# A training pass with half of its steps done once per pair of tiles, and its backward part one slot later

## The diff under test

The prediction, the error ET with its sum, the value products, the output product wo, and the copies OT, SW and SWB are done once per segment with 256 columns (the first of the two tiles alone in the memory segment), not once per tile. PT, HT, OT, ET and SWB become twice as wide, or get a second place; HH gets three places and U two. pv moves to the even slot, wo, pred and v to the odd one, v ahead of pred. The backward pass (dh, er, dw1, dw2, dz, db1) of a tile runs in slot `s + 2` instead of `s + 1`, and phase B has one slot more at its end. The diff, cut to its core:

```diff
-    E1 = sb("E1", [P, TILES])
-    PT = sb("PT", [P, NB, P])
-    OT = sb("OT", [P, P])
-    SW, SWB = sb("SW", [P, 2, T]), sb("SWB", [P, 2, P])
-    TH, HH = sb("TH", [P, HID]), sb("HH", [P, 2, HID])
-    HT = sb("HT", [P, NC, P])
-    ET, ER = sb("ET", [P, 2, P]), sb("ER", [P, 2, P])
-    U, DZ = sb("U", [P, HID]), sb("DZ", [P, 2, HID])
+    E1 = sb("E1", [P, N])
+    PT = sb("PT", [P, 2, NB, P])
+    OT = sb("OT", [P, T])
+    SW, SWB = sb("SW", [P, 2, T]), sb("SWB", [P, T])
+    TH, HH = sb("TH", [P, HID]), sb("HH", [P, 3, HID])
+    HT = sb("HT", [P, NC, T])
+    ET, ER = sb("ET", [P, 2, T]), sb("ER", [P, 2, P])
+    U, DZ = sb("U", [P, 2, HID]), sb("DZ", [P, 2, HID])
...
-    psWO, psER = psM[:, 0:P], psM[:, P:2 * P]
-    psPred, psPV = psZ[:, 0:P], psD[:, 0:P]
+    psWO, psER = psM[:, 0:T], psM[:, T:T + P]
+    psPred, psPV = psZ[:, 0:T], psD[:, 0:T]
...
-        for s in range(-4, TILES + 1):
+        for s in range(-4, TILES + 2):
             yield from slot(s)
             yield s
 
...
+    def tiles_of(b):
+        return [i for i in (2 * b, 2 * b + 1) if tile(i)]
+
+    def width(b):
+        return P * len(tiles_of(b))
...
         def dh(i):
-            wait_t(pe, "et", i)
+            b, t = i // 2, i % 2
+            wait_s(pe, "et", b)
             if i == 0:
                 pe.wait_ge(S["etw"], 1)
-            wait_t(pe, "ot", i + 1)
-            nc.tensor.matmul(psD[:], ET[:, i % 2, :], w2[:], start=True, stop=True).then_inc(S["dh_ps"], 1)
+            wait_t(pe, "dz", i - 1)
+            wait_s(pe, "ot", b + t)
+            nc.tensor.matmul(psD[:], ET[:, b % 2, t * P:(t + 1) * P], w2[:], start=True, stop=True).then_inc(S["dh_ps"], 1)
 
         def z1(i):
             b, t = i // 2, i % 2
             wait_s(pe, "zT", b)
-            wait_t(pe, "et", i - 1)
+            if t == 0:
+                wait_s(pe, "et", b - 1)
+            else:
+                wait_t(pe, "h2", i - 1)
             if b == 0:
                 pe.wait_ge(A["mixed"], 2 * B - 2)
                 nc.tensor.matmul(psZ[:], XT0[:, PM:PM + P], w1_t[:], start=True, stop=False)
...
         def er(i):
-            passed(i + 1)
-            wait_t(pe, "et", i)
-            nc.tensor.transpose(psER, ET[:, i % 2, :], ident[:]).then_inc(S["er_ps"], 1)
+            b, t = i // 2, i % 2
+            passed(i + 2)
+            wait_s(pe, "et", b)
+            nc.tensor.transpose(psER, ET[:, b % 2, t * P:(t + 1) * P], ident[:]).then_inc(S["er_ps"], 1)
 
...
-        def pred(i):
-            wait_t(pe, "hT", i)
-            wait_t(pe, "h2", i)
+        def pred(b):
+            wait_t(pe, "hT", 2 * b + 1)
+            wait_t(pe, "h2", 2 * b + 1)
             for n in range(NC):
-                mm = nc.tensor.matmul(psPred, w2_t[:, n, :], HT[:, n, :], start=(n == 0), stop=(n == NC - 1), skip_group_check=True)
+                mm = nc.tensor.matmul(psPred[:, 0:width(b)], w2_t[:, n, :], HT[:, n, 0:width(b)], start=(n == 0), stop=(n == NC - 1), skip_group_check=True)
             mm.then_inc(S["pred_ps"], 1)
 
...
@@ -1460,23 +1472,24 @@
             if b == 0:
                 pe.wait_ge(S["folded"], 2)
             wait_s(pe, "v", b - 1)
-            wait_t(pe, "sw", 2 * b - 4)
-            wait_t(pe, "er", 2 * b - 5)
+            wait_t(pe, "er", 2 * b - 6)
             for t in range(NT):
                 mm = nc.tensor.transpose(psM[:, t * P:(t + 1) * P], Z[:, b % UN, t, :], ident[:])
             mm.then_inc(S["zT_ps"], 1)
 
-        def pv(i):
-            b, t = i // 2, i % 2
-            wait_t(pe, "pt", i)
+        def pv(b):
+            wait_t(pe, "pt", 2 * b + 1)
             wait_s(pe, "v", b)
-            wait_t(pe, "dz", i - 2)
-            if i == 0:
+            wait_t(pe, "dz", 2 * b - 2)
+            if b == 0:
                 pe.wait_ge(A["ot"], 2 * B)
-            for blk in range(2):
-                for h in range(H2):
-                    mm = nc.tensor.matmul(psD[HD2 * h:HD2 * h + HD2, PM * blk:PM * blk + PM], V[:, b % 2, 2 * t + blk, HD2 * h:HD2 * h + HD2],
-                                          PT[:, 2 * (h // 2) + blk, PM * (h % 2):PM * (h % 2) + PM], start=True, stop=True, skip_group_check=True)
+            for i in tiles_of(b):
+                t = i % 2
+                for blk in range(2):
+                    for h in range(H2):
+                        at = t * P + PM * blk
+                        mm = nc.tensor.matmul(psD[HD2 * h:HD2 * h + HD2, at:at + PM], V[:, b % 2, 2 * t + blk, HD2 * h:HD2 * h + HD2],
+                                              PT[:, t, 2 * (h // 2) + blk, PM * (h % 2):PM * (h % 2) + PM], start=True, stop=True, skip_group_check=True)
             mm.then_inc(S["pv_ps"], 1)
 
...
         def v(b):
             wait_s(pe, "k", b)
             wait_s(pe, "q", b)
-            wait_t(pe, "sw", 2 * b - 3)
-            wait_t(pe, "er", 2 * b - 4)
+            wait_s(pe, "sw", b - 2)
+            wait_t(pe, "er", 2 * b - 5)
             for n in range(NT):
                 if b == 0:
...
-        def wo(i):
-            passed(i)
-            wait_t(pe, "ot", i)
-            nc.tensor.matmul(psWO, wo_t[:], OT[:], start=True, stop=True, skip_group_check=True).then_inc(S["wo_ps"], 1)
+        def wo(b):
+            passed(2 * b + 1)
+            wait_s(pe, "ot", b)
+            nc.tensor.matmul(psWO[:, 0:width(b)], wo_t[:], OT[:, 0:width(b)], start=True, stop=True, skip_group_check=True).then_inc(S["wo_ps"], 1)
 
         def slot(s):
-            if tile(s - 1):
-                dh(s - 1)
+            odd, b = s % 2 == 1, s // 2
+            if tile(s - 2):
+                dh(s - 2)
             if tile(s):
                 z1(s)
             if tile(s + 1):
                 pt(s + 1)
             if s == 0:
                 yield
-            if tile(s - 1):
-                er(s - 1)
-            if tile(s):
-                wo(s)
-            if tile(s - 1):
-                dw1(s - 1)
+            if tile(s - 2):
+                er(s - 2)
+            if odd and seg(b):
+                wo(b)
+            if tile(s - 2):
+                dw1(s - 2)
             yield
             if tile(s):
                 hT(s)
-            if tile(s - 1):
-                dw2(s - 1)
+            if tile(s - 2):
+                dw2(s - 2)
             if s % 2 == 0 and seg((s + 4) // 2):
                 zT((s + 4) // 2)
-            if tile(s):
-                pred(s)
-            if tile(s + 1):
-                pv(s + 1)
+            if not odd and seg(b):
+                pv(b)
+            if odd and seg((s + 3) // 2):
+                v((s + 3) // 2)
+            if odd and seg(b):
+                pred(b)
             if s % 2 == 0 and seg((s + 4) // 2):
                 qk((s + 4) // 2)
             if s % 2 == 1 and seg((s + 3) // 2):
                 scores((s + 3) // 2)
-                v((s + 3) // 2)
 
         yield from steps(slot)
 
...
-        def sw(i):
-            b, t = i // 2, i % 2
-            wait_t(act, "wo_ps", i)
+        def sw(b):
+            wait_s(act, "wo_ps", b)
             wait_dma(act, sw_out, b - 2)
-            wait_t(act, "swb", i - 4)
-            nc.scalar.activation(SW[:, b % 2, t * P:(t + 1) * P], psWO, ACT.Copy).then_inc(S["sw"], 1)
+            wait_s(act, "swb", b - 2)
+            nc.scalar.activation(SW[:, b % 2, 0:width(b)], psWO[:, 0:width(b)], ACT.Copy).then_inc(S["sw"], 1)
 
...
         def er(i):
             wait_t(act, "er_ps", i)
-            if tile(i + 1):
-                wait_t(act, "wo_ps", i + 1)
+            if i % 2 == 1 and seg((i + 1) // 2):
+                wait_s(act, "wo_ps", (i + 1) // 2)
             wait_t(act, "dw2_ps", i - 2)
             nc.scalar.activation(ER[:, i % 2, :], psER, ACT.Copy).then_inc(S["er"], 1)
 
         def hT(i):
             wait_t(act, "hT_ps", i)
-            wait_t(act, "pred_ps", i - 1)
-            nc.scalar.activation(HT[:].rearrange("p c t -> p (c t)"), psR[:], ACT.Copy).then_inc(S["hT"], 1)
+            b, t = i // 2, i % 2
+            wait_s(act, "pred_ps", b - 1)
+            nc.scalar.activation(HT[:, :, t * P:(t + 1) * P], psR[:].rearrange("p (c t) -> p c t", c=NC), ACT.Copy).then_inc(S["hT"], 1)
 
         def exps(i, half):
             b, t = i // 2, i % 2
@@ -1613,10 +1628,10 @@
 
         def pt(i):
             wait_t(act, "pt_ps", i)
-            wait_t(act, "pv_ps", i - 1)
+            wait_s(act, "pv_ps", i // 2 - 1)
             if i == 0:
                 act.wait_ge(A["pv_ps"], NG * B)
-            nc.scalar.activation(PT[:].rearrange("p n q -> p (n q)"), psR[:], ACT.Copy).then_inc(S["pt"], 1)
+            nc.scalar.activation(PT[:, i % 2, :, :].rearrange("p n q -> p (n q)"), psR[:], ACT.Copy).then_inc(S["pt"], 1)
 
...
-        def ot(i):
-            wait_t(act, "pv_ps", i)
-            wait_t(act, "wo_ps", i - 1)
-            nc.scalar.activation(OT[:], psPV, ACT.Copy).then_inc(S["ot"], 1)
+        def ot(b):
+            wait_s(act, "pv_ps", b)
```

(61 more changed lines are left out.)

## The program it belongs to

```python
def _swa(x_in, wq, wk, wv, wo):          # 4 heads of 32, window 64, plus 64 memory tokens
    ...
    attn = jax.nn.softmax(logits, axis=-1)
    out = jnp.einsum('bhqk,bhkd->bhqd', attn, v)
    return out @ wo.T
def _mlp(w1, b1, w2, b2, x):             # 128 -> 512 -> 128
    return jax.nn.silu(x @ w1.T + b1) @ w2.T + b2
...
out_swa = _swa(x_in, wq, wk, wv, wo)
def loss_fn(params):
    pred = _mlp(*params, k_flat)
    return 0.5 * jnp.sum((pred - v_flat) ** 2)
grads = jax.grad(loss_fn)((w1, b1, w2, b2))
upd = jax.tree_util.tree_map(lambda p, g: (1.0 - alpha) * p - theta * g, (w1, b1, w2, b2), grads)
out_mem = _mlp(*upd, k_flat).reshape(x_in.shape)
```

## The kernel as it stood

| what | value |
|---|---|
| time, median of 3 | 1333.78 us |
| profiled execution, its time and its span | 1335.17 us, 1333.4 us |
| TensorE busy, share of the span | 1282.6 us, 96% |
| VectorE, ScalarE, GpSimd busy | 81%, 65%, 38% |
| granted TensorE clock, mean | 0.993 |
| dw2 of two even slots, start (one segment apart) | 799.96 and 814.99 us |
| odd slot: pred starts, pv starts | 815.85, 816.92 us |
| odd slot: mask product, scores, v start | 802.26, 802.49, 803.47 us |
| odd slot: dh starts | 804.02 us |

### Profiler output for the unedited kernel

How to read it: one execution, slowest core, us unless ns; L and a number is a source line. 1 busy time by engine, 2 the same in 40 slices (tenths; PEclk the granted TensorE clock), 3 DMA queues, 4 the chain that set the end, 5 groups by cost and what they waited for, 6 DMA issues and landing times.

```text
span 1333.4 us, 32474 instructions
## 1 busy us (share of the span) xinstructions
PE 1282.6 (96%) x10587; PEld 845.6 (63%) x10587; DVE 1079.7 (81%) x2310; ACT 868.4 (65%) x2184; POOL 507.4 (38%) x816
## 2 busy tenths in 40 slices
PE   6889999999999999988999999999999998999996
PEld 5545555555555555545666666666666665888885
DVE  4789999999999999866788878787888875777775
ACT  2268888888888888875555655566655653656563
POOL 4546666666666677532111111111111100333332
PEclk9999999999999999999999999999999999999998
DMA  2322222222233332200100010000000001223231
GB/s 56 101 84 81 83 81 82 81 79 81 85 90 103 106 88 83 78 27 17 37 29 25 30 50 30 28 25 30 29 29 25 21 13 44 81 84 92 84 89 31
DMA packets 102107, 79.67 MB, mean 60 GB/s; under 512 B 13797, under 2 KB 95270, under 8 KB 101942
## 3 DMA queue, kind: packets, MB, share of 16 engines
q1 hardware_dynamic: 100964, 77.05, 20.1%
q10 hardware_dynamic: 978, 0.54, 0.2%
HBM read 49.76 MB, written 27.79 MB: 58 GB/s over the span
## 4 chain that ended last, share of the span: by engine, by line
PE 49%; issue 1%; DVE 1%; ACT 1%; POOL 0%; POOLq 0%; DVEq 0%; ACTq 0%
PE b_psZ L1455 4%; PE b_psD L1376 4%; PE b_psZ L1387 4%; PE b_g L1439 4%; PE d_psH L1986 4%; PE b_g L1426 4%; PE d_psO L1995 4%; PE b_psM L1488 2%; PE b_psR L1432 2%; PE b_psL L1417 2%; PE b_psR L1448 2%; PE b_psD L1478 2%; PE b_psM L1500 1%; PE d_psV L2027 1%; PE b_psM L1508 1%
## 5 line engine op out<-in xcount | busy, mean ns | idle before, releaser
L835 DVE TENSOR_REDUCE a_MX<-a_psS 128x4 f32<-128x1024 f32 x248 | 303.2, 1223 | 37.3 <-PE a_psS L322 34.6
L632 ACT ACTIVATE a_PT<-a_psE 128x1024 f32<-128x1024 f32 x252 | 259.9, 1031 | 83.6 <-PE a_psE L339 83.5
L1852 POOL TENSOR_TENSOR b_SWB<-b_b2col,b_SW 128x128 f32<-128x128 f32 x65 | 38.7, 595 | 356.2 <-ACT b_SW L1571 356.2
L355 PE MATMUL a_psV<-a_PT,a_VX 128*32 128x256 f32 x2048 | 137.0, 385 | 0.6 <-ACT a_PT L632 0.6
L1590 ACT ACTIVATE b_TH<-b_psZ 128x512 f32<-128x512 f32 x65 | 38.8, 597 | 128.2 <-PE b_psZ L1387 124.4
L322 PE MATMUL a_psS<-a_KS,a_QS 48*128 48x256 f16 x992 | 97.3, 274 | 10.4 <-DVE a_MX L835 9.5
L339 PE MATMUL a_psE<-a_QS,a_KS 50*128 50x256 bf16 x1008 | 97.4, 270 | 3.3 <-ACT a_PT L632 3.2
L1610 ACT ACTIVATE b_PR<-b_psL,b_mx 128x128 f32<-128x128 f32 x260 | 92.9, 368 | 1.0
L355 PEld LDWEIGHTS a_psV<-a_PT,a_VX 128*32 128x32 f32 x2048 | 53.4, 109 | 51.4 <-issue 28.5
L1738 DVE SCALAR_TENSOR_TENSOR b_HH<-b_TH,b_psZ 128x512 f32<-128x512 f32 x65 | 44.8, 689 | 44.1 <-ACT b_TH L1590 44.0
L322 PEld LDWEIGHTS a_psS<-a_KS,a_QS 48*128 48x128 bf16 x992 | 28.6, 94 | 79.1 <-DVE a_MX L835 45.9
(11 more groups left out here) (305 smaller groups left out, 3339.5 us busy)
## 6 DMA issues: line engine op xcount, KB each, us to landing
a_KS<-kparts SPq DMA_DIRECT2D x63, 192.0 KB
a_QS<-qparts SPq DMA_DIRECT2D x126, 96.0 KB
qparts<-a_QP SPq DMA_DIRECT2D x64, 96.0 KB, 2.2
a_X<-x_in SPq DMA_DIRECT2D x32, 128.0 KB, 2.3
kparts<-a_KP SPq DMA_DIRECT2D x64, 64.0 KB, 2.1
x<-a_X SPq DMA_DIRECT2D x32, 128.0 KB, 1.8
b_X<-x SPq DMA_DIRECT2D x32, 128.0 KB, 2.1
zT<-b_XT SPq DMA_DIRECT2D x32, 128.0 KB, 1.8
```

Source lines behind the costliest of these rows:

```text
L355: mm = nc.tensor.matmul(psV[32 * h:32 * h + 32, 0:T], VX[:, b % UV, kt, at:at + 32], PT[:, gg, kt, h, :], start=(gg == 0 and kt == 0), sto ...
L632: nc.scalar.activation(PT[:, g % 2, :, h:h + 2, :].rearrange("q k s t -> q s k t"), shifted_banks(b, p), ACT.Exp).then_inc(S["exp"], 1)
L835: nc.vector.reduce_max(MX[:, b % 2, :].rearrange("q (s n) -> q s n", s=2)[:, :, 2 * p:2 * p + 2], score_banks(b, p)[:], AX.X).then_inc(S[" ...
```

## Measured

Run time went up by 0.87%.

The changed kernel takes 1346.57 us (median of 4 runs, 1344.58 to 1348.98), the kernel before 1333.82 us on the same chip: 12.75 us slower, ratio 1.0087 with a 95% interval of 1.0070 to 1.0104. Executions of one kernel differ with TensorE's granted clock: the kernel before took 1332.92 us at a mean of 0.994 and 1338.84 at 0.988. At the same mean clock of 0.994, two of the changed kernel took 1344.58 and 1344.74 us and six of the kernel before, measured beside the experiments, 1332.92 to 1333.57: about 11.5 us slower.

The account below looks back on a forecast made before the run. TensorE was taken to bound the second phase: 15.03 - 0.3 + 0.6 = about 15.3 us a segment, 0.25 x 28 = 7 us more, the closing slot about offset by the tail's seams. Forecast 1340 us, range 1327 to 1348.

Parts of the forecast that it names:

- The terms of the steady stretch: Second phase, steady segments: 15.03 - 0.3 + 0.6 = about 15.3 us each, 0.25 x 28 = 7 us more.
- dh cannot start sooner: Even slot: dh waits for OT's 256-column copy, starting about 5.1 to 5.2 us after z1's end; before, 5.46.
- the even slot gets 0.3 us shorter: Even slot: loses a prediction of 0.98 and an output product of 0.22 us, but shortens only 0.3 us.
- the odd one 0.6 us longer: Odd slot: takes 1.72 + 0.43 + 0.43 for 1.07 + 0.36 + 0.55 + 0.22 us, plus two seams of 0.1.
- the waits for HH and OT: Even slot: hT's load waits about 0.2 us for HH; the next dh must wait for OT's copy, 0.38 us.
- The wide prediction: Odd slot: one prediction of 256 columns should take 1.72 us, against 0.98 and 1.07 for the two before.
- the two seams of 0.1 us: Odd slot: two seams of 0.1 us, counted in its 0.6 us of added length.
- The step that failed: Phase end: the closing slot with backward work alone costs about what the tail's merged seams give back.
- The other side: Whole kernel: no wait appears in the even slot, seams are won, about 1326 us; faster by over 0.2%: 0.27.
- The strongest case for faster: Even slot: exponentials and OT copy run ahead, ScalarE and VectorE being under 85% busy; about 1326 us, faster 0.27.

## Afterwards

### Why the prediction was right in direction and had half of the size

The change made the kernel 12.75 us slower, 1346.57 us against 1333.82; between executions at the same mean clock it is about 11.5 us. The forecast was slower, 1340 us with a range from 1327 to 1348.

**The main cause: the even slot became shorter than its dependence chain.** In a segment of two slots, merging won about 0.3 us of TensorE: the prediction took 1.82 instead of 0.98 + 1.07 us, the value products 0.58 instead of 0.73 without their new wait, v 0.45 instead of 0.55, and about 0.2 us of it was given back where other groups now meet a change of shape. But it took one prediction and one output product out of the even slot and put them into the odd one. In the even slot nothing made the chain shorter that runs from z1 over tanh, HH, the row maximum, the exponentials, the XT copy and the OT copy to the next dh. TensorE therefore waits three times, about 0.2 us each, for HH ahead of hT, for XT ahead of qk and for OT ahead of dh. The even slot went from 7.18 only to 6.91 us and the odd one from 7.85 to 8.41: 15.32 us a segment instead of 15.02, 8.6 us over the 29 steady segments. Moving the transposes zT ahead of hT and the OT copy between the exponentials, with the same work, gave 1336.50 us and segments of 14.94 to 15.09 us, since two of the waits were gone. The third is shown by filling it: two extra transposes of 0.22 us in that place left the segment at 15.32 us.

**The terms of the steady stretch held, with two of them slightly small.** The forecast said that dh cannot start sooner than 5.1 to 5.2 us after z1's end, since it waits for a wider OT copy: it starts at 810.04, z1's group ends at 804.95, 5.09 us. It said that the even slot gets 0.3 us shorter (0.27) and the odd one 0.6 us longer (0.56), 15.3 us a segment (15.32). It named the waits for HH and OT, but not the one for XT. The wide prediction, put at 1.72 us, took 1.82; the two seams of 0.1 us that it added in the odd slot covered that. It made 7 us of the stretch, 28 segments at 0.25; it was 29 at 0.296, 8.6 us.

**The step that failed is the end of the phase.** The forecast said that the closing slot with backward work alone costs about what the merged seams of the tail give back, so nothing net. From the last z1 to phase D it went from 12.74 to 17.33 us: 4.6 us. In the last slots of both kernels TensorE waits 0.4 to 1.1 us for its inputs ahead of each dh, so there is little that a won seam could shorten. The backward pass of the last tile, which now follows another one with no forward pass beside it, adds 3.6 us: dh, er, dw1, dw2 and a wait of 0.67 us for DZ. With that pass left out altogether the kernel took 1342.63 us and the way was 13.71 us. The other 1.0 us comes from the last prediction, which is twice as wide, and the wait for its ET. What the forecast did not count either is that the other end gains: the opening up to the first z1 is 0.8 us shorter and the first segment 0.7, since less backward work stands there; with 0.2 us in the last three slots ahead of the last z1 this gives back 1.6. The ends are thus 3.0 us where the forecast had none. 8.6 + 3.0 on top of 1333.8 gives 1345.4 us; the 1.2 us left to the median are within what the granted clock makes of two executions.

**The other side did not come.** The strongest case for faster was that ScalarE and VectorE, both under 85% busy, would run ahead. Their share of the span is 64% and 80% after the change, and TensorE waits for both. A busy share says how much an engine has to do, not how soon after z1 a certain copy can be ready. Making the copies early by delaying the exponentials showed the same from the other end: the even slot fell to 6.61 us, the odd one rose to 9.01 because pt waited for the normalisation behind the exponentials, and the kernel took 1357.25 us.

**What merging is worth.** With the prediction issued as sixteen narrow passes in the place of eight wide ones it took 1.88 instead of 1.82 us and a segment 15.37 instead of 15.32; the kernel took 1347.63 us, which can't be told from the changed kernel. The Trainium skill, "Perfetto Trace Analysis", section "Matmuls", says that larger matmuls are more efficient than smaller ones when possible. Here the trace agrees by 0.06 us in 1.9 only. The seam, what a group takes beyond its columns where it meets another one, is the larger part: the same dh takes 0.86 us behind a group of 128x128 weights and 0.96 behind scores with 64 rows. The Trainium skill, "TensorEngine Tiling (Array Packing)", section "Key Properties", says that changing the tiling mode drains TensorE; these 0.1 us agree with it.

### What to carry to other kernels

In a software pipeline whose slots have fixed dependence chains, count per slot, not per period: from the slot's first matmul to the last copy that the next slot waits for. Work that is moved out of a slot gains nothing once TensorE's share there is shorter than that chain, and costs in full where it goes. Count both ends too: a stage that moves one slot later adds a pass to the drain, once, and takes one out of the opening. They need not cancel: here the drain grew by 4.6 us and the opening gave back 1.5, since TensorE waits for its inputs there, up to 1.2 us for one XT copy. In a phase of 65 tiles the ends were a quarter of the loss. And before a copy is moved ahead in an engine's queue, look for what waits for the operations that it passes.

### What was not expected of the hardware

The time at which the second phase gets going differs between executions, though the program ahead of it is the same in all these kernels. Its first group of matmuls starts at 585.26 us before the change and at 582.96 after it. The first z1 of the form above came at 639.7 and 636.7 us, and at 636.7, 637.2, 639.6, 639.7 and 640.4 in the five experiments. Part of it is TensorE's granted clock early in the run (columns: us, busy time and instructions of PE, PEld, DVE, ACT and POOL, clock, DMA share, GB/s), before the change:

```profile
20.00:40.00 20.00, 16.21 (x76) 12.80 (x75) 7.85 (x29) 5.35 (x12) 9.12 (x17) 0.83 0.23 64
```

and after it:

```profile
20.00:40.00 20.00, 16.20 (x76) 12.13 (x76) 8.48 (x30) 5.69 (x13) 9.80 (x18) 0.91 0.22 64
```

At a mean of 0.83 and 0.91 both contain a stretch at the lower of the two levels, 1.2 GHz; before it TensorE had been busy for 9.75 of the 10 us from 10 to 20 in both. The spans of the two profiled executions thus differ by 2.3 us for a reason that lies ahead of the phase. Stretches measured between two marks inside the phase are free of it, as long as the clock is 1.00 in them: with the two extra transposes the mean clock was 0.91 between 600 and 640 us, and the first z1 came 56.1 us after the phase's first group instead of 53.7.
